# Two convolutions over a graph: the root chain of a node's group norm joined to that of the messages two tiles on

### What does this kernel compute?

```python
def group_norm(x, gamma, beta, num_groups=8, eps=1e-05):
    xr = x.reshape(n, 8, 16)
    mu = xr.mean(-1, keepdims=True)
    var = ((xr - mu) ** 2).mean(-1, keepdims=True)
    return ((xr - mu) * jax.lax.rsqrt(var + eps)).reshape(n, c) * gamma + beta

def mesh_conv(x, src, dst, ea, w1, b1, g, bt, w2, b2):
    m = jnp.concatenate([x[dst], x[src], ea], axis=-1) @ w1 + b1
    m = jax.nn.silu(group_norm(m, g, bt))           # of every message
    m = m @ w2 + b2
    out = jax.ops.segment_sum(m, dst, num_segments=n)
    return out / jnp.clip(cnt, 1.0)[:, None]

h = mesh_conv(x, ..., c1_...)
h = jax.nn.silu(group_norm(h, n1_g, n1_b))          # of every node
h = h + (jax.nn.silu(t_emb) @ tm_w + tm_b)
h = mesh_conv(h, ..., c2_...)
h = jax.nn.silu(group_norm(h, n2_g, n2_b))
h = h + x                                           # then q, k, v of h
```

### What does the change do?

`inverse_root` is split: its first step, and the eight that follow as `root_steps`. In `conv_pass` the sums of squares of a node tile's mean get a tile of their own (`gv`). In tile t the eight columns of node tile t-2 are placed behind the columns of the messages of tile t, and one chain of eight steps takes both roots. The node's mean has two buffers; its norm, activation, and projection come one tile later. At the end the last two node tiles have a root chain of their own each.

```diff
-def inverse_root(nc, link, v, y, w, scale, out=None, floor=None):
+def inverse_root(nc, link, v, y, w, scale):
+    link(nc.vector.tensor_scalar(v, v, scale, EPS, ALU.mult, ALU.add))
+    root_steps(nc, link, v, y, w, y)
...
             for t in range(TILES):          # tensor
-                if t >= 2:
-                    project(t - 2)
+                if t >= 3:
+                    project(t - 3)
...
-            project(last - 1)
+            project(last - 2)
             total(last)
             second(last)
+            project(last - 1)
             project(last)
...
                 if t >= 1:                  # scalar
                     second(t - 1)
-                    project(t - 1)
+                if t >= 2:
+                    finish(t - 2)
+                    project(t - 2)
                 activate(t)
+            rows(last - 2)
+            finish(last - 1)
+            second(last)
+            project(last - 1)
+            finish(last)
             rows(last - 1)
-            second(last)
             project(last)
             rows(last)
...
             def root(t):                    # vector
                 n = SLOTS[t]
+                k = 8 * n + (8 if t >= 2 else 0)
                 ve.wait_ge(s_red, TILE_UNITS[t][-1] + 1)
+                out = proot[:, 0:k] if k <= 256 else y[:, 1, 0:k]
+                v = y[:, 0, 0:8 * n].rearrange("p (k g) -> p k g", g=8)
+                if t >= 2:
+                    nc.vector.tensor_scalar(y[:, 0, 8 * n:k], gv[:, :], 1.0 / 16, EPS, ALU.mult, ALU.add)
+                link(nc.vector.scalar_tensor_tensor(out=v, in0=v, scalar=1.0 / 16,
+                                                    in1=bc(K.floor[:, OFF[t]:OFF[t] + n].unsqueeze(2), [P, n, 8]),
+                                                    op0=ALU.mult, op1=ALU.add))
+                root_steps(nc, link, y[:, 0, 0:k], y[:, 1, 0:k], y[:, 2, 0:k], out)
...
+            def node_squares(t):
                 ve.wait_ge(s_ys, t + 1)
+                link(nc.vector.tensor_reduce(gv[:, :], osq[:, :].rearrange("p (g f) -> p g f", g=8), AX.X, ALU.add))
...
+            def late_norm(t):
+                inverse_root(nc, link, gv[:, :], y[:, 1, 0:8], y[:, 2, 0:8], 1.0 / 16)
+                norm(t, y[:, 1, 0:8])
...
                 out = root(t)
                 scale(t, out)
                 if t >= 1:
                     mean(t - 1)
-                    norm(t - 1)
+                if t >= 2:
+                    norm(t - 2, out[:, 8 * SLOTS[t]:8 * SLOTS[t] + 8])
                 weigh(t)
                 if t >= 1:
-                    finish(t - 1)
+                    node_squares(t - 1)
+                if t >= 2:
+                    finish(t - 2)
                 shift(t)
+            project(last - 2)
+            late_norm(last - 1)
+            finish(last - 1)
+            mean(last)
+            node_squares(last)
+            late_norm(last)
             project(last - 1)
-            mean(last)
-            norm(last)
             finish(last)
             project(last)
```

More of the change, by code:

```diff
@@ L159, with root_steps @@
 RS1 = 0.375 ** 0.2
-def inverse_root(nc, link, v, y, w, scale, out=None, floor=None):
[L165 to L169, removed]
+def inverse_root(nc, link, v, y, w, scale):
+    link(nc.vector.tensor_scalar(v, v, scale, EPS, ALU.mult, ALU.add))
+    root_steps(nc, link, v, y, w, y)
+def root_steps(nc, link, v, y, w, out):
     link(nc.vector.tensor_scalar(y.bitcast(I32), v.bitcast(I32), -0.5, float(0x5f3759df), ALU.mult, ALU.add))
@@ L176, in inverse_root @@
     link(nc.vector.scalar_tensor_tensor(out=v, in0=w, scalar=-10.0 / 3.0 * RS1 ** 2, in1=w, op0=ALU.add, op1=ALU.mult))
-    link(nc.vector.scalar_tensor_tensor(out=y if out is None else out, in0=v, scalar=5.0 * RS1 ** 4, in1=y,
-                                        op0=ALU.add, op1=ALU.mult))
+    link(nc.vector.scalar_tensor_tensor(out=out, in0=v, scalar=5.0 * RS1 ** 4, in1=y, op0=ALU.add, op1=ALU.mult))
 MATS = ["L1_gnn_W2", "L2_gnn_ow", "L3_gnn_W", "L2_gnn_c1_w2", "L2_gnn_c2_w2"]
@@ L1257, in conv_pass @@
         sq = B.sb("squares", [P, SB, UMAX, D], F32, ph)
-        y = B.sb("group_root", [P, 3, max(SLOTS) * 8], F32, ph)
+        y = B.sb("group_root", [P, 3, max(SLOTS) * 8 + 8], F32, ph)
         accT = B.sb("accT", [P, P], F32, ph)
-        o = B.sb("mean", [P, D], F32, ph)
+        o = B.sb("mean", [P, 2, D], F32, ph)
         osq = B.sb("mean_squares", [P, D], F32, ph)
         h = B.sb("h", [P, D], F32, ph)
-        g8 = B.sb("node_root", [P, 3, 8], F32, ph)
+        gv = B.sb("node_squares", [P, 8], F32, ph)
         pad = B.sb("minus_pads", [P, TILES], F32, ph)
@@ L1373, in second, with finish @@
                 ac.wait_ge(s_y, t + 1)
-                nc.scalar.activation(osq[:, :], o[:, :], ACT.Square).then_inc(s_ys, 1)
+                nc.scalar.activation(osq[:, :], o[:, t % 2, :], ACT.Square).then_inc(s_ys, 1)
+            def finish(t):
                 ac.wait_ge(s_g, t + 1)
-                nc.scalar.activation(o[:, :], o[:, :], ACT.Silu).then_inc(s_o, 1)
+                nc.scalar.activation(o[:, t % 2, :], o[:, t % 2, :], ACT.Silu).then_inc(s_o, 1)
             def project(t):
@@ L1394, in _ @@
                 squares(units[0])
-                if t >= 2:
-                    rows(t - 2)
+                if t >= 3:
+                    rows(t - 3)
                 for u in units[1:]:
@@ L1450, in scale @@
                 mt = m[:, mat[t]:mat[t] + n, :].rearrange("p k (g f) -> p (k g) f", g=8)
-                link(nc.vector.tensor_tensor(mt, mt, bc(out.unsqueeze(2), [P, 8 * n, 16]), ALU.mult))
+                link(nc.vector.tensor_tensor(mt, mt, bc(out[:, 0:8 * n].unsqueeze(2), [P, 8 * n, 16]), ALU.mult))
             def weigh(t):
@@ L1462, in mean, with norm @@
                 ve.wait_ge(s_w2, t + 1)
-                if t:
-                    ve.wait_ge(s_k, t)
-                nc.vector.scalar_tensor_tensor(out=o[:, :], in0=K.r[c + "b2"][:, :], scalar=has[:, t:t + 1],
+                if t >= 2:
+                    ve.wait_ge(s_k, t - 1)
+                nc.vector.scalar_tensor_tensor(out=o[:, t % 2, :], in0=K.r[c + "b2"][:, :], scalar=has[:, t:t + 1],
                                                in1=pn2[:, P:2 * P], op0=ALU.mult, op1=ALU.add).then_inc(s_y, 1)
-            def norm(t):
+            def node_squares(t):
                 ve.wait_ge(s_ys, t + 1)
[L1470 to L1475, removed]
+                link(nc.vector.tensor_reduce(gv[:, :], osq[:, :].rearrange("p (g f) -> p g f", g=8), AX.X, ALU.add))
+            def norm(t, r):
+                o3 = o[:, t % 2, :].rearrange("p (g f) -> p g f", g=8)
+                link(nc.vector.tensor_tensor(o3, o3, bc(r.unsqueeze(2), [P, 8, 16]), ALU.mult))
+                link(nc.vector.tensor_tensor(o[:, t % 2, :], o[:, t % 2, :], K.r[nm + "g"][:, :], ALU.mult))
+                nc.vector.tensor_tensor(o[:, t % 2, :], o[:, t % 2, :], K.r[nm + "b"][:, :], ALU.add).then_inc(s_g, 1)
+            def late_norm(t):
+                inverse_root(nc, link, gv[:, :], y[:, 1, 0:8], y[:, 2, 0:8], 1.0 / 16)
+                norm(t, y[:, 1, 0:8])
             def finish(t):
@@ L1481, in finish @@
                         ve.wait_ge(M.s_t, t)
-                    nc.vector.tensor_tensor(h[:, :], o[:, :], K.r["L2_gnn_tm_b"][:, :], ALU.add).then_inc(s_k, 1)
+                    nc.vector.tensor_tensor(h[:, :], o[:, t % 2, :], K.r["L2_gnn_tm_b"][:, :], ALU.add).then_inc(s_k, 1)
                 else:
-                    nc.vector.tensor_tensor(K.H[:, t, :], K.H[:, t, :], o[:, :], ALU.add).then_inc(s_k, 1)
+                    nc.vector.tensor_tensor(K.H[:, t, :], K.H[:, t, :], o[:, t % 2, :], ALU.add).then_inc(s_k, 1)
             def project(t):
@@ L1501, in _ @@
                     message(u)
-                    if k == 0 and t >= 2:
-                        project(t - 2)
+                    if k == 0 and t >= 3:
+                        project(t - 3)
                     if k:
```

### What does the profiler show before the change?

One profiled execution on the slowest core, in us unless ns is written; L12 is line 12 of the kernel. 1 busy time (PEld: TensorE's weight loads), 2 busy tenths in 40 slices (PEclk: granted clock), 3 DMA queues, 4 the chain that ended last, 5 costly groups with the idle time before them and its releaser, 6 DMA issues. The chain is left out here.

```text
span 3912.7 us, 24218 instructions
## 1 busy us (share of the span) xinstructions
PE 1804.5 (46%) x6337; PEld 1034.9 (26%) x6338; DVE 2216.7 (57%) x4773; ACT 612.5 (16%) x1634; POOL 2590.2 (66%) x2732
## 2 busy tenths in 40 slices
PE   0234432443210011776676676676343345544553
PEld 0222221222100000443454343454222223221221
DVE  5657664666432233786797786797565678111111
ACT  0122221222100000232222222222000001000000
POOL 0277755774477776777773777773777674677776
PEclk9856655666555555788787887787566566676776
DMA  2133324333122322222221223221334432122321
GB/s 52 53 93 90 95 69 64 95 81 78 49 56 55 54 56 50 53 56 54 53 56 32 56 60 55 56 58 37 105 105 104 90 108 76 49 53 52 53 53 44
DMA packets 139466, 255.16 MB, mean 65 GB/s; under 512 B 51672, under 2 KB 83907, under 8 KB 139322
## 3 DMA queue, kind: packets, MB, share of 16 engines
q0 software_dynamic: 98960, 233.47, 25.0%
q1 hardware_dynamic: 40362, 20.09, 1.9%
HBM read 236.81 MB, written 16.55 MB: 65 GB/s over the span
## 5 line engine op out<-in xcount | busy, mean ns | idle before, releaser
L1284 POOL DMA_INDIRECT rows<-convolution_rows,sources x850 | 815.8, 960 | 325.7 <-issue 255.7
L154 POOL DMA_INDIRECT rows<-second_rows,sources x425 | 401.3, 944 | 205.8 <-issue 129.2
L154 POOL DMA_INDIRECT rows<-attention_rows,sources x425 | 402.9, 948 | 200.3 <-issue 128.6
L706 POOL DMA_INDIRECT rows<-first_rows,source_rows x425 | 402.3, 947 | 182.2 <-issue 128.0
L154 POOL DMA_INDIRECT rows<-last_rows,sources x425 | 401.3, 944 | 170.4 <-issue 129.2
L1757 DVE TENSOR_TENSOR rows<-rows,edge_weights 128x1024 f32<-128x1024 f32 (+6 forms) x65 | 66.7, 1027 | 444.1 <-DMA rows<-last_rows,sources 442.2
L1310 PE MATMUL node<-one_over_count,messages 128*128 128x128 f32 x1700 | 282.1, 344 | 52.0 <-ACT messages L1367 52.0
L1144 DVE TENSOR_REDUCE acc<-rows 128x128 f32<-128x1792 f32 (+15 forms) x25 | 94.8, 3792 | 359.9 <-DMA rows<-second_rows,sources 359.9
L1310 PEld LDWEIGHTS node<-one_over_count,messages 128*128 128x128 f32 x1700 | 278.3, 259 | 76.3 <-ACT messages L1367 69.8
L1297 PE MATMUL message<-conv_edge_w,meta_T 128*128 128x512 f32 (+3 forms) x468 | 255.5, 631 | 83.8 <-DVE messages L1428 77.1
L1728 PE MATMUL edge_weights<-L_edge_w,meta_T 128*128 128x512 f32 (+3 forms) x234 | 160.7, 826 | 244.3 <-DVE rows L1757 241.3
(11 more groups left out here) (374 smaller groups left out, 3753.0 us busy)
## 6 DMA issues: line engine op xcount, KB each, us to landing
rows<-convolution_rows,sources POOLq DMA_INDIRECT x850, 2.5
rows<-first_rows,source_rows POOLq DMA_INDIRECT x425, 2.6
rows<-second_rows,sources POOLq DMA_INDIRECT x425, 2.5
rows<-attention_rows,sources POOLq DMA_INDIRECT x425, 2.8
rows<-last_rows,sources POOLq DMA_INDIRECT x425, 2.5
convolution_rows<-new_rows SPq DMA_DIRECT2D x50, 64.0 KB, 1.6
attention_rows<-new_rows SPq DMA_DIRECT2D x25, 128.0 KB
own_projection<-x_by_degree SPq DMA_DIRECT2D x1, 1700.0 KB, 9.5
```

Source lines behind the costliest of these rows:

```text
L154: nc.gpsimd.indirect_dma_start(out=G[:, at[t] + f - OFF[t], 0:width], out_offset=None, in_=table, in_offset=bass.IndirectOffsetOnAxis(ap=K ...
L706: nc.gpsimd.indirect_dma_start(out=G[:, at[t] + f - OFF[t], :], out_offset=None, in_=K.t0, in_offset=bass.IndirectOffsetOnAxis(ap=raw[:, f ...
L1284: nc.gpsimd.indirect_dma_start(out=G[:, uat[u] + k, :], out_offset=None, in_=K.tb[i], in_offset=bass.IndirectOffsetOnAxis(ap=K.idx[:, f0 + ...
```

### What were the times without the change?

| | |
|---|---|
| time, median of 3 runs | 3913.66 us (3909.62 to 3914.83) |
| time of the profiled execution | 3915.15 us |
| its span | 3912.7 us |
| busy in the span: GpSimd, VectorE, TensorE, ScalarE | 2590.2, 2216.7, 1804.5, 612.5 us |
| gathers of the two convolutions | first at 1566.4, last at 2688.1 us |

### What did the forecast say?

Gathers pace each convolution, but VectorE's backlog ends it, with rows capping the gain. Gains of 14.5 us in the first and 18.5 us in the second sum to 33 us off 3913.7 us: 3881 us, range 3867 to 3895 us.

### Did it help?

The edit saved 0.69% of the run time.

The changed kernel takes 3884.59 us (median of 6 runs, 3882.99 to 3885.80) against 3911.64 us of the kernel before (6 runs, 3907.30 to 3914.83). The ratio is 0.9931, with a 95% interval of 0.9920 to 0.9942, so the change brings 27 us, and the interval reaches from 23 to 31 us.

What follows compares the result with a forecast made beforehand.

Steps and rivals of the forecast that it cites:

- Who ends the pass: In each convolution, GpSimd's gathers set the pace but VectorE ends the pass; only shedding in the last twelve tiles counts.
- the 11.2 us: VectorE's waits from 1900 us to the first convolution's end: longest one on ScalarE, 11.2 us, none for gathered rows.
- What a tile sheds: VectorE per tile: 1.82 us and a 0.37 us wait removed, small additions given back, net 1.9 us, 23 us a pass.
- The nine operations' 1.82 us: Per tile on VectorE, the change removes nine operations on 128x8, from 2006.60 to 2008.42, worth 1.82 us.
- The extra operation on 8 columns: Per tile on VectorE, the change adds one 128x8 operation, costing 0.2 us.
- The cap: Near each pass's end, arriving rows cap the gain; slack plus the last three tiles gives 15.5 us in the first convolution.
- the slack: First convolution, third tile from the end: rows landing near 2079 us are used at 2088.87 us, about 10 us later.
- The last three tiles: Each of the last three tiles of the first convolution sheds 1.9 us beyond the slack.
- The tail: First convolution's end: late chain mostly under the wait for the last sum, projections following one another; costs 0.5 to 1 us.
- The second convolution: Two more VectorE additions of 0.28 us per tile make a deeper backlog; gain 18.5 us, against 14.5 us in the first.
- The sum: Both convolutions' gains together: 33 us off 3913.7 us.

### Why was the prediction right, and which of its terms were off?

The main cause of the 27 us: behind the tile of 41 slots, the thirteenth of 25, VectorE works through a backlog of gathered rows, and that backlog sets the end of each convolution. Joining the two root chains takes nine operations of about 0.2 us from it in every tile there, until VectorE catches up with the gathers and waits for rows again. With a spare chain of nine operations, whose result nothing reads, put back in the thirteen tiles from the largest on, the kernel took 3907.90 us, 7.5 us under the kernel before; put into the eleven tiles ahead of them it took 3888.54 us, 26.8 us under, so there it cost nothing. The stage order that came with the change is the smaller part: with the node stages later but each with a chain of its own, the kernel took 3905.04 us, 10.3 us under. With the chain left out and the stages in the order of before it took 3890.56 us, 21.8 us under a kernel before of 3912.38 us.

**Who ends the pass.** The prediction said that GpSimd's gathers pace the convolution, that VectorE ends it, and that only what is shed behind the largest tile counts. The traces and the two kernels with a spare chain bear this out. Two details were off. The largest tile's own node work comes after its last rows and counts too, so thirteen tiles and not twelve; as rows cap the gain, that number does not enter the sum. And the 11.2 us that it read as the longest wait, on ScalarE, are the total of twelve waits of at most 3.1 us; the longest single one, 5.71 us, is for TensorE's last sum. That VectorE had no wait for rows there holds all the same.

**What a tile sheds.** It said 1.9 us; 2.13 us were measured in the third tile from the end. The nine operations' 1.82 us were right. The extra operation on 8 columns was put at 0.2 us and cost 0.08 us, as the operation behind it does not wait on it, and the norm's first operation followed the mean by 0.27 us, which it does not need. The Trainium skill, "VectorE: DVE Perf Modes", section "Rules for kernel authors", says of chained operations: "Minimize op *count*, not sems". This case agrees on the count, with 1.82 us for nine operations on 8 columns each. On the waits it does not: 0.20 us from start to start with a wait between two such operations, and 0.08 us without.

**The cap.** It said that the rows of the last tiles cap the gain. They do: in the third tile from the end VectorE waited 1.46 us for rows, and with two more operations left out of twenty tiles the time was 3885.14 us against 3884.59 us (30.2 and 27.1 us under the kernel before beside each), while the wait there was 1.86 us. What was mis-sized is the slack, the time by which those rows lay ready before VectorE came to add them. The prediction put it at 10 us in the first convolution, from rows that it had landing near 2079 us. Counted from the first gather, that addition came at 522.44 us before and at 515.88 us after, so the slack was 6.6 us. The gather of the last of these rows, first before and then after:

```profile
2078.12 0.94 POOL L1284 DMA_INDIRECT rows<-convolution_rows,sources  x1 [0.30 <-issue]
```

```profile
2076.80 0.94 POOL L1284 DMA_INDIRECT rows<-convolution_rows,sources  x1 [0.30 <-issue]
```

After, the addition waits for these rows and starts at 2080.68 us, 3.88 us behind the start of their gather. By the same 3.88 us they could be used near 2082 us in the trace before, which is an estimate, and not near 2079 us.

**The last three tiles.** Put at 1.9 us each, they shortened by 2.86, 2.16 and 2.53 us in the first pass. The first of these includes a wait for squares of 0.65 us that fell under the wait for rows, and the last one a wait of 0.41 us for a sum of TensorE, which ran at a higher granted clock after. This gave back half of what the slack had lacked.

**The tail.** A cost of 0.5 to 1 us was put on the root chain of the last node tile but one, which now comes late, and on the projections, which follow one another; none came. From the end of the last shift of messages to the next pass, the first convolution took 17.42 us before (2134.98 to 2152.40) and takes 16.54 us now (2119.24 to 2135.78). That chain runs whole under TensorE's last sum. VectorE before, at the last mean:

```profile
2141.86 0.35 DVE L1465 SCALAR_TENSOR_TENSOR mean<-L_gnn_c_b,has_edges,node 128x128 f32<-128x128 f32 x1 [5.71 <-PE node L1317]
```

and after, from the start of that chain to the last mean:

```profile
2120.33 0.16 DVE L164 TENSOR_SCALAR node_squares<-node_squares 128x8 f32<-128x8 f32 x1
2120.53 0.17 DVE L171 TENSOR_SCALAR group_root<-node_squares 128x8 int32<-128x8 int32 x1
...
2125.38 0.35 DVE L1480 SCALAR_TENSOR_TENSOR mean<-L_gnn_c_b,has_edges,node 128x128 f32<-128x128 f32 x1 [1.63 <-PE node L1317]
```

A wait of 5.71 us became the chain and a wait of 1.63 us. That the tail even shrank is not the work of the chain: 0.74 of the 0.88 us lie between the last shift and the last mean, in TensorE's last sum, and in the second convolution the same sum went the other way and its tail grew by 0.80 us, from 16.54 to 17.34 us. The sum in the first convolution, before and after, then in the second, before and after:

```profile
2136.23 4.21 PE L1310 MATMUL node<-one_over_count,messages 128*128 128x128 f32 x18 [0.41 <-ACT messages L1367]
```

```profile
2120.49 3.78 PE L1310 MATMUL node<-one_over_count,messages 128*128 128x128 f32 x18 [0.41 <-ACT messages L1368]
```

```profile
2723.59 3.02 PE L1310 MATMUL node<-one_over_count,messages 128*128 128x128 f32 x18
```

```profile
2690.41 3.83 PE L1310 MATMUL node<-one_over_count,messages 128*128 128x128 f32 x18
```

From each sum's start to the product behind it the mean granted clock was 0.50 (1.2 GHz), 0.63, 0.78 and 0.63, the last three means between the levels of 1.2 and 2.4 GHz. Nothing was tried that sets it. So the first pass, put at 14.5 us, gained 15.0 us by terms that were off both ways, and that they nearly cancelled is in part luck.

**The second convolution** was put at 18.5 us and gained 15.8 us, the largest miss. The prediction gave it 4 us more than the first, for a deeper backlog from its two more additions per tile. Its slack was 9.7 us (the addition came 524.33 us behind the first gather before and 514.59 us after), so 3.2 us more than in the first, not 4, and on a base that was 3.4 us too large. Of the 3.2 us, 1.9 us are VectorE's later addition before (524.33 against 522.44 us) and 1.3 us are rows that could be used earlier (514.59 against 515.88 us). The last three tiles gave 6.8 us and the tail took 0.8 us, which makes the 15.8 us.

The two additions themselves cost nothing where they stand, since they lie in a wait. The same place of a tile of 16 slots in the first convolution and of one in the second, both before:

```profile
2014.31 1.21 DVE L1428 TENSOR_TENSOR messages<-rows,message 128x1024 f32<-128x1024 f32 x1
2015.44 0.28 DVE L1489 TENSOR_TENSOR own_part<-node,L_gnn_c_b 128x128 f32<-128x128 f32 x1
2015.64 1.21 DVE L1428 TENSOR_TENSOR messages<-rows,message 128x1024 f32<-128x1024 f32 x1
2017.42 2.35 DVE L1435 TENSOR_REDUCE group_root<-squares 128x64 f32<-128x1024 f32 x2 [0.57 <-ACT squares L1356]
...
2602.65 0.28 DVE L1491 TENSOR_TENSOR own_part<-node,L_gnn_qb 128x128 f32<-128x128 f32 x1
2602.85 0.28 DVE L1494 TENSOR_TENSOR new_rows<-node,L_gnn_kb 128x128 f32<-128x128 f32 x1
2603.05 0.28 DVE L1495 TENSOR_TENSOR new_rows<-node,L_gnn_vb 128x128 f32<-128x128 f32 x1
2603.25 1.21 DVE L1428 TENSOR_TENSOR messages<-rows,message 128x1024 f32<-128x1024 f32 x1
2604.64 2.35 DVE L1435 TENSOR_REDUCE group_root<-squares 128x64 f32<-128x1024 f32 x2 [0.17 <-ACT squares L1356]
```

With no wait between them the two additions take 0.20 us each from start to start, 0.40 us in all, and the wait for ScalarE's squares behind them falls from 0.57 to 0.17 us, by the same 0.40 us. In that trace these waits are 11.2 us from 1900 us to the end of the first convolution and 6.3 us from 2440 us to the end of the second.

**The sum.** 33 us were forecast; the two passes of the profiled executions show 30.8 us and the medians 27.1 us. The profiled execution of the kernel before took 3915.15 us, 3.5 us over the median of its six runs, which lie 7.5 us apart, so the difference between these two figures is within what the runs spread.

### What carries over to other kernels?

An engine that lags behind a steady supplier is worth relieving only from the place where it last caught up: look for the last wait for the supplier's data and count what is shed after it. The gain ends where the waits come back; date the supplier's last arrivals by when their data landed, not when they were issued, and work ahead of that point is then no longer worth removing. A short chain of dependent operations on a few columns is nearly all fixed cost, so let it ride on a longer chain of the same steps, even at the price of a stage more of delay, if the end of the loop has a wait under which the left-over chain can run.

### What did the runs show of the hardware?

The fixed part of a VectorE operation rules at these sizes. A step of the root chain took 0.17 us on 8 columns and 0.27 us on 104, and eight columns more added about 0.01 us. An operation on 8 columns with no wait behind it was followed 0.08 us after its start.

TensorE ran the same sum of the last tile but one at its two levels in the two profiles. The rows are stretches of the first convolution before and after (stretch, length, busy time and count of each engine, granted clock, DMA share, GB/s):

```profile
2121.80:2126.90 5.10, 5.09 (x24) 5.09 (x24) 3.89 (x13) 1.26 (x3) 0.00 (x0) 0.50 0.04 13
```

```profile
2108.60:2111.30 2.70, 2.70 (x24) 2.70 (x24) 1.77 (x5) 1.25 (x3) 0.00 (x0) 1.00 0.08 24
```

The granted clock was 0.50 (1.2 GHz) before and 1.00 (2.4 GHz) after; TensorE had waited 1.55 and 1.52 us for ScalarE just ahead; some 3 us earlier it had stood idle for 1.93 us, waiting for VectorE, in the trace before, and not in the one after. The sum's 22 matmuls took 5.06 and 2.72 us. In the trace before this left VectorE a wait of 0.41 us at the next mean; after, there was none there. What decided the level was not tried.
